# Slot sums spread over four steps, and the row statistics moved behind the softmax weights

**Trace summary.** How to read it: one execution, slowest core, us unless ns; L and a number is a source line. 1 busy time by engine, 2 the same in 40 slices (tenths; PEclk the granted TensorE clock), 3 DMA queues, 4 the chain that set the end, 5 groups by cost and what they waited for, 6 DMA issues and landing times.

```text
span 347.4 us, 7118 instructions
## 1 busy us (share of the span) xinstructions
PE 329.5 (95%) x2320; PEld 284.3 (82%) x2320; DVE 261.0 (75%) x749; ACT 198.8 (57%) x406; POOL 209.2 (60%) x353
## 2 busy tenths in 40 slices
PE   8899998999998999999999999999999999999981
PEld 6597856999898998898989989986889886877750
DVE  5989898675789798788787877766953766477873
ACT  3367225567768759668569677666754336313521
POOL 5600156879687776974976884746575335235782
PEclk9999999999999999999999999999999999999997
DMA  7999975232323232232241200008900000000797
GB/s 271 261 321 353 343 216 182 93 114 69 109 74 114 71 98 88 62 119 65 62 122 62 86 9 2 0 0 271 314 1 2 1 2 0 0 0 3 291 393 283
DMA packets 40934, 42.79 MB, mean 123 GB/s; under 512 B 3245, under 2 KB 32045, under 8 KB 40898
## 3 DMA queue, kind: packets, MB, share of 16 engines
q1 hardware_dynamic: 38944, 40.19, 35.4%
q10 hardware_dynamic: 1666, 1.49, 1.3%
q0 software_dynamic: 288, 0.66, 0.7%
HBM read 32.18 MB, written 8.39 MB: 117 GB/s over the span
## 4 chain that ended last, share of the span: by engine, by line
PE 56%; DVE 14%; POOL 7%; issue 7%; ACT 7%; DMA 6%; SPq 1%; DVEq 0%; ACTq 0%; POOLq 0%
PE psum L456 13%; PE psum L457 12%; PE psum L458 12%; PE psum L1741 4%; PE psum L2003 3%; DMA xT<-in_xT 3%; POOL X L604 3%; PE psum L1770 3%; DMA encw<-in_enc,rowi 2%; ACT th L1320 2%; DVE st L971 2%; PE psum L1721 2%; PE psum L1805 1%; DVE xhT_lo L958 1%; PE psum L1952 1%
## 5 line engine op out<-in xcount | busy, mean ns | idle before, releaser
L456 PE MATMUL psum<-GW_hi,hT_hi 128*128 128x292 f32 (+1 forms) x256 | 78.6, 307 | 0.0
L458 PE MATMUL psum<-GW_lo,hT_hi 128*128 128x292 f32 (+1 forms) x256 | 74.0, 289 | 0.0
L457 PE MATMUL psum<-GW_hi,hT_lo 128*128 128x292 f32 (+1 forms) x256 | 73.9, 289 | 0.0
L604 POOL TENSOR_TENSOR X<-X,th 128x512 f32<-128x512 f32 x32 | 38.3, 1196 | 29.0 <-ACT th L1320 28.5
L456 PEld LDWEIGHTS psum<-GW_hi,hT_hi 128*128 128x128 f32 x256 | 48.5, 189 | 1.8 <-issue 1.4
L457 PEld LDWEIGHTS psum<-GW_hi,hT_lo 128*128 128x128 f32 x256 | 48.4, 189 | 0.0
L458 PEld LDWEIGHTS psum<-GW_lo,hT_hi 128*128 128x128 f32 x256 | 48.1, 188 | 0.0
L599 POOL TENSOR_TENSOR hT_lo<-xT,hT_hi 128x512 fp32r<-128x512 f32 x30 | 39.1, 1304 | 2.0 <-DVE stack L982 2.0
L971 DVE BATCH_NORM_STATS2 st<-X 128x6 f32<-128x512 f32 x32 | 22.2, 693 | 22.6 <-POOL X L604 22.6
L456 PE MATMUL psum<-xhT_hi,w_hi 128*128 128x256 f32 x128 | 38.0, 297 | 1.1 <-issue 1.0
L457 PE MATMUL psum<-xhT_hi,w_lo 128*128 128x256 f32 x128 | 36.1, 282 | 0.0
(11 more groups left out here) (316 smaller groups left out, 919.0 us busy)
## 6 DMA issues: line engine op xcount, KB each, us to landing
xT<-in_xT SPq DMA_DIRECT2D x32, 256.0 KB, 2.8
X<-in_x SPq DMA_DIRECT2D x32, 256.0 KB, 3.5
out<-ost SPq DMA_DIRECT2D x32, 256.0 KB, 2.8
WhhT<-in_WhhT SPq DMA_DIRECT2D x1, 3072.0 KB, 12.9
WihT<-in_WihT SPq DMA_DIRECT2D x4, 768.0 KB, 6.8
Wo<-in_wo ACTq DMA_DIRECT2D x4, 256.0 KB, 4.4
WvpT<-in_WvpT SPq DMA_DIRECT2D x4, 256.0 KB, 5.2
WaT<-in_WaT SPq DMA_DIRECT2D x1, 1024.0 KB, 12.1
```

Source lines behind the costliest of these rows:

```text
L456: pe.matmul(out, w_hi, m_hi, start=start, stop=False)
L457: pe.matmul(out, w_lo, m_hi, start=False, stop=False)
L458: return pe.matmul(out, w_hi, m_lo, start=False, stop=stop)
L604: pool.tensor_tensor(tile_x(r), tile_x(r), halves(th[:, :]), ALU.add).then_inc(S("x2"), 1)
```

**Old kernel.**

| what | value |
|---|---|
| time, median of 3 runs | 349.73 us (349.35 to 350.6) |
| time of the profiled execution | 349.35 us |
| its span | 347.4 us |
| TensorE matmuls busy | 329.5 us (95%) |
| VectorE busy | 261.0 us (75%) |
| ScalarE busy | 198.8 us (57%) |
| GpSimd busy | 209.2 us (60%) |
| slot-sum matmuls (L1741) | 128 records, 380/382/433 ns min/median/max, from 129.2 us to 257.1 us |
| VectorE waits for the slot sums (L1016) | 7.7 us, 7 times |

**Task.**

```python
# first layer (cat = [context, normalised x]); its result is added to x
score = einsum('nqh,hk,nlk->nql', decoder_h_t, W_a, encoder_outputs)   # masked to a window
context = einsum('nql,nlh->nqh', softmax(score) * gauss, encoder_outputs)
x = x + tanh(cat @ W_c.T)
# second layer, on the normalised x
h = gelu(concat([x, slot_mean]) @ w1 + b1)
route_logits = (h @ w2 + b2) / (abs(tau) + 0.1)
topk_vals, topk_idx = top_k(route_logits, 8)
alpha = (one_hot(topk_idx, 64) * softmax(topk_vals)[..., None]).sum(-2)
slot_input = einsum('bts,btd->bsd', alpha, x)
denom = alpha.sum(axis=1) + 1e-08
si = slot_input / denom[..., None]
# a GRU step, attention between the slots and a layer norm follow, then
out = einsum('bts,bsd->btd', alpha, slot_values) @ wo + bo
```

**Patch.** The slot sums of a batch are issued one tile per step, in steps 4b + 12 to 4b + 15, instead of all four in step 4b + 15; the semaphore `si` is counted per tile, and its waits are adapted. After the loop the first tile of batch 5 comes ahead of a wait, the other three where all four were; batches 6 and 7 keep their places. On VectorE `stats1(s + 3)` moves from between the row maxima and the softmax weights to behind the weights (and the low slot sums), in every step.

```diff
@@ -1005,14 +1005,14 @@
                 link(v.reciprocal(krec[:, :], ksum[:, :]), "top")
                 v.wait_ge(S("rs2"), TPB * (b + 1))
                 link(v.tensor_tensor(kr[:, :], krec[:, :], r2all[:, TPB * b:TPB * (b + 1)], ALU.mult), "top")
-                wait(v, S("si"), b - 3)
+                wait(v, S("si"), TPB * (b - 2))
                 if b // 2 >= 2:
                     v.wait_ge(S("tt"), b // 2 - 1)
                 v.tensor_tensor(A2[:, b // 2 % 2, :, par * NS:(par + 1) * NS], kept[:, :, :], bc(kr[:, :], NS, 2),
                                 ALU.mult).then_inc(S("a2"), 1)
 
         def slot_inputs(b):
-            v.wait_ge(S("si"), b + 1)
+            v.wait_ge(S("si"), TPB * (b + 1))
             link(v.tensor_scalar(den[:, :], SI[:, HALF + 1:XW], 1e-8, None, ALU.add), "top")
             link(v.reciprocal(rden[:, :], den[:, :]), "top")
             wait(v, S("st"), b)
@@ -1032,16 +1032,14 @@
                 scores_max(s)
                 if s == 0:
                     low_values(2)
-                if live(s + 3) and s:
-                    stats1(s + 3)
                 weights_of(s)
                 if s == 0:
                     stats1(2)
             for b in range(NB):
                 if SLOT_STEP[b] + TPB == s:
                     low_slot_sums(b, trX)
-            if s == 0:
-                stats1(3)
+            if live(s + 3):
+                stats1(s + 3)
             if s in TOPK_STEP:
                 logits_out(TOPK_STEP.index(s))
             extras(s)
@@ -1728,19 +1726,17 @@
                 last = pe.transpose(LG[:, j * P:(j + 1) * P], lgT[:, j * P:(j + 1) * P], ident[:, :])
             last.then_inc(S("lg"), 1)
 
-        def slot_sums(b, lo=0, hi=TPB):
-
-            if lo == 0:
+        def slot_sums(b, q):
+
+            if q == 0:
                 pe.wait_ge(S("a2"), b + 1)
                 pe.wait_ge(S("gh"), 2)
                 wait(pe, S("sin"), b)
-            pe.wait_ge(S("ms2"), TPB * b + hi)
-            for q in range(lo, hi):
-                al = A2[:, b // 2 % 2, q, b % 2 * NS:(b % 2 + 1) * NS]
-                for h in range(2):
-                    last = pe.matmul(SI[h * NS:(h + 1) * NS, 0:XW], al, X[:, TPB * b + q, h, :], start=q == 0, stop=q == TPB - 1)
-            if hi == TPB:
-                last.then_inc(S("si"), 1)
+            pe.wait_ge(S("ms2"), TPB * b + q + 1)
+            al = A2[:, b // 2 % 2, q, b % 2 * NS:(b % 2 + 1) * NS]
+            for h in range(2):
+                last = pe.matmul(SI[h * NS:(h + 1) * NS, 0:XW], al, X[:, TPB * b + q, h, :], start=q == 0, stop=q == TPB - 1)
+            last.then_inc(S("si"), 1)
 
         def turn_alpha(b, bank, slots):
             wait(pe, S("siv"), 2 * slots)
@@ -1820,8 +1816,9 @@
             if s in TOPK_STEP:
                 turn_logits(TOPK_STEP.index(s))
             for b in range(NB):
-                if s == SLOT_STEP[b] + TPB - 1:
-                    slot_sums(b)
+                q = s - SLOT_STEP[b]
+                if live(q, 0, TPB):
+                    slot_sums(b, q)
 
             turns = [b for b in range(NB) if s == SLOT_STEP[b] + TPB or (b % 2 and s == SLOT_STEP[b] + 1)]
             if turns:
@@ -1847,12 +1844,14 @@
 
         turn_weights(31)
         context(31)
+        slot_sums(5, 0)
         pe.wait_ge(S("th"), NT - 1)
         turn_slots(4, TURN)
         first_layer(32, 0)
         first_layer(32, 1)
         logits(6)
-        slot_sums(5)
+        for q in range(1, TPB):
+            slot_sums(5, q)
         turn_rows(30, 4, 2)
         turn_logits(6)
         turn_slots(5, TURN)
@@ -1864,9 +1863,11 @@
         gate_sum(0, 0, 0, HN)
         turn_alpha(5, trX, 0)
         logits(7)
-        slot_sums(6, 0, 2)
+        slot_sums(6, 0)
+        slot_sums(6, 1)
         turn_logits(7)
-        slot_sums(6, 2, TPB)
+        slot_sums(6, 2)
+        slot_sums(6, 3)
         gate_sum(0, 2, 0, HN)
 
         pe.wait_ge(S("te"), EP)
@@ -1874,7 +1875,8 @@
         pe.matmul(trX, ones[:, :], rows[:, :], start=True, stop=True).then_inc(S("bp_all"), 1)
         turn_slots(6, TURN, 2)
         gate_sum(0, 1, 0, HN)
-        slot_sums(7)
+        for q in range(TPB):
+            slot_sums(7, q)
         gate_sum(1, 0, 0, HN)
         turn_slots(7, TURN, 2)
         pe.wait_ge(S("te"), NPAIR)
```

**Effect.** Run time went up by 0.96%.

The changed kernel took 353.30 us (median of 4 runs, 352.97 to 353.72) against 349.72 us before: ratio 1.0096, 95% interval 1.0073 to 1.012, so 3.6 us slower. A second measurement gave 352.66 against 348.94 us, 3.7 us.

A forecast was written before the change was run, and what follows sets the result against it. The prediction took TensorE, full at the full clock, to set the time: 349.7 + 5.6 for 16 added groups - 0.5 in the tail = 354.8 us, range 352.0 to 356.3.

The forecast's parts named there:

- The price per group, 0.35 us: TensorE: each added slot-sum group costs 0.15 us going in and 0.20 coming out, whatever its length; 16 groups, 5.6 us.
- TensorE has no wait to lose: TensorE, busy 25.00 of 25.00 us from 155 to 180 us: added work moves the end one for one.
- Moving the statistics: VectorE: statistics behind the softmax weights release these earlier and slot inputs wait less, but TensorE gains nothing; no cost counted.
- The tail: After the loop: batch 5's lone piece, just ahead of a 0.53 us TensorE gap, may fill it: -0.5 us.
- no new stall: Slot sums: a batch's weights are written in the step before the one that reads them, so no added wait.
- The strongest way to the other side: TensorE: short groups hide leaving latency; softmax chain and tail outweigh entries, about 348.5 us; faster by over 0.3%: chance 0.04.

**Why the prediction was right in direction and size, and where its steps missed.**

**Main cause.** The spread slot sums keep their work but form 16 more groups on TensorE, and each group of plain fp32 matmuls with 64 columns of weights costs about 0.35 us for entering and leaving, whether it had four passes or sixteen. A lone group took 0.59 us for four passes worth 0.43, and the matmul behind it 0.31 instead of 0.12 us. With only the grouping changed (four groups in the old step, nothing moved on the other engines) the kernel took 355.1 us against 349.6, and steps 11 to 31 of its loop together 4.5 us more (a step is the distance between the starts of two context matmuls). With fp32r operands at the same places, two passes a group, a step was 5.49 us, that is 5.24 without a group plus two passes of 0.12, with no price left. With plain fp32 and 128 columns it was 6.11 us, again without a price, and with plain fp32 and 64 columns in one half 6.45 us for the same length of passes. The Trainium skill, page "TensorEngine Tiling (Array Packing)", section "Key Properties", says that changing the tiling mode drains TensorE. The stop seen at 64 columns, where the next weight load idled 0.39 us, and its absence at 128 columns agree with this; that the fp32r groups with 64 columns showed no stop means that the width alone does not bring it.

**The price per group, 0.35 us: right.** The prediction took 0.15 us for going in and 0.20 us for coming out from groups of four and two tiles, and held it for one. Batch 4, where the kernel before had no wait to take the groups in, lost 0.99 us in steps 28 to 31 for three added groups, 0.33 each: a group that has transposes behind it, as that of tile 0, pays a little less. For 15 groups in the loop this is 5.0 us, not 5.25. The prediction called it a price of entering and leaving and named no reason; "plain fp32" would have been the wrong one, since full-width plain fp32 pays nothing.

**"TensorE has no wait to lose": wrong as a step, by 2.1 us.** It was read from one stretch, 155 to 180 us (25.00 of 25.00 us busy), and used for the whole loop. With the sums alone spread, and the statistics in their old place, the loop lost 2.88 us and not 4.95. TensorE of the kernel before did wait in steps 12 and 17, and the lone groups took these waits in. By the lengths of the steps it also lost a little in 21 and 25: they took 5.59 and 6.11 us, where the kernel with four groups in one step, which has no group there, took 5.45 and 5.89. In step 12 (chain of waits) and in step 17 (timeline) of the kernel before:

```profile
110.92 0.50 PE psum L1805 x2
111.42 0.47 issue
111.89 0.36 PE psum L456
```

```profile
145.91 0.63 PE L1770 MATMUL psum<-ident,xh 128*128 128x128 f32 x4 [0.66 <-ACT alT L1339]
```

In the changed kernel the transposes of step 17 start without an idle time:

```profile
147.63 0.60 PE L1766 MATMUL psum<-ident,xh 128*128 128x128 f32 x4
```

Steps 12 and 17 grew by 0.08 and -0.11 us, where full lone groups made steps 22 and 29 longer by 0.78 and 0.79.

**"Moving the statistics" costs nothing: wrong, by 0.9 us.** The prediction saw an earlier release of the softmax weights, behind which the statistics were moved, and no loss on VectorE. But the statistics had filled VectorE's wait for the exponential, and so had cost the weights little: in most steps the work on them (L977) started 0.79 instead of 0.95 us behind the start of L967, which asks for the exponential. What VectorE waited for between 105 and 235 us (us in total, times, longest), before:

```profile
DVE den L1016 <- PE psum L1741: 4.9, 5, 1.3
DVE erec L977 <- ACT e L1301: 1.7, 3, 0.6
```

and after:

```profile
DVE erec L977 <- ACT e L1299: 12.1, 21, 0.6
```

The wait for the slot sums is gone, as forecast, and one for the exponential of 0.6 us in most steps has come. In step 10 the late statistics also pushed the top-8 subtraction (L996) onto a running GpSimd addition. VectorE and GpSimd in the changed kernel:

```profile
100.25 0.16 DVE L977 RECIPROCAL erec<-esum 128x1 f32<-128x1 f32 x1 [0.58 <-ACT e L1299]
...
101.99 1.05 DVE L996 TENSOR_TENSOR lsub<-lgs,m 128x256 f32<-128x256 f32 x1
...
105.58 0.21 DVE L967 TENSOR_SCALAR nmr<-negmax,rr 128x1 f32<-128x1 f32 x1
```

```profile
101.57 1.19 POOL L604 TENSOR_TENSOR X<-X,th 128x512 f32<-128x512 f32 x1 [1.27 <-ACT th L1318]
```

The scaled row maxima (L967), which the exponential waits for, came 0.85 us later (105.58 against 104.73 us), and behind them on ScalarE the exponential, the normalised rows, the tanh, the GELUs and the copy that the context waits for. TensorE stood idle for 0.43 us ahead of the transposes of those rows and for 0.63 us ahead of the context; step 11 took 6.87 instead of 5.95 us. With only the statistics moved the kernel took 351.35 us against 349.58; with only the sums spread 351.75 against 348.94; with both 352.66, on the same chip as the sums alone. The intervals of the last two overlap, and an earlier measurement of the sums alone gave 353.38 us; the 0.9 us is placed by the traces, whose loops lost 3.81 us with both and 2.88 with the sums alone, 0.92 of the difference in step 11. So the order cost 1.8 us alone but 0.9 us beside the spread sums: the later losses that it had alone, in steps 16, 17 and 24, did not show there.

**The tail: right in size, with a wait that was not forecast.** The 16th group and the gap in front of which it was put were to come to 0.35 - 0.5 = -0.15 us; the part behind the loop became 0.2 us shorter. But the prediction expected no new stall, as the weights of a batch are written in the step before. The weights of batch 5 were ready only at 238.43 us, and the group began at 238.47, about 0.3 us behind the end of the context in front of it (an estimate: the two context matmuls start at 237.91 and take 0.24 in the chain elsewhere).

The sum with the measured sizes: 5.0 for the groups, -2.1 taken in by waits, +0.9 for the order, -0.2 in the tail = 3.6 us; measured 3.6 us. The forecast of +5.1 us (354.8 us) was high because its two wrong steps missed in opposite directions and the larger one, the waits, won. That the result still came within 1.5 us of it is in part luck: without the cost of the order it would have been 2.4 us off. The strongest way to the other side (short groups don't pay on leaving) is refuted: the lone group pays 0.19 us on leaving.

**What stays open.** Why fp32r groups with 64 columns show no stop, and whether they would in both halves, was not settled. Nor is it shown why the late statistics stall TensorE in step 11 and not in each step of its kind: the subtraction was slow (1.05 to 1.08 us) in five of its eight runs in the changed kernel. Each of the three kernels with other operands was run once; their steps with a lone group and nothing else (14, 18, 22, 26 and 30) agree within 0.02 us in each.

**What to carry to other kernels.**

On a full TensorE count the changes of kind in the stream, not only the passes: here 64-column plain fp32 work cost about 0.35 us per uninterrupted group, so put such groups together (the twelve passes of batch 5 right behind the logits, which are of the same kind, took 1.33 us, 0.11 each, and paid nothing to go in). Full width saved the price but nothing in all: with twice the time of passes a step took 6.11 us, against 6.02 with the lone 64-column group. Before calling an engine full, look at every stretch of the loop, since a few waits can take in new work. An operation that stands between a request and its answer costs its engine nothing there; moved behind the answer, it leaves a wait (21 of them here, 12.1 us in all), of which the kernel paid 0.9 us, and 1.8 us without the spread sums.

**What was not expected of the hardware.**

- Plain fp32 with 128 columns of weights entered and left the fp32r stream free of charge (a step of 6.11 us = 5.24 + 0.87), with 64 columns it cost 0.34 us more (6.45 us). At 64 columns in both halves a tile took 0.59 us in the chain with its entry, in one half 1.02: the halves work side by side.
- A VectorE subtraction of two operands on chip took 1.05 us, not 0.42, when it started 0.42 us after a GpSimd addition of 1.19 us: it ended at 103.04, GpSimd at 102.76. In the kernel before it started ahead of the addition (101.37 against 101.66 us) and took its 0.42 us. In the changed kernel all five that started inside such an addition took 1.05 to 1.08 us, the other three 0.42. One of these three stood among other GpSimd work (four `tensor_tensor` in 5.68 us from 251.00 us on), so the contention is shown for this addition alone. The Trainium skill, page "SBUF — State Buffer", section "Who interferes with whom", says that a VectorE instruction with two SBUF inputs contends with a GpSimd instruction that reads SBUF; this trace agrees.
- With the sums alone spread, 5.0 us of added group prices on an engine that was busy for 95% of the span cost 2.9 us in the loop; the rest went into losses that sat in four of 21 steps.
